# Two edge passes over a graph: dense batches start one group earlier, and ScalarE fetches part of the gathered rows

### Which function is being tuned?

```python
def _L0_gnn_ref(x, src, dst, edge_type, W_rel, W_self, b_conv, ...):   # N=12500, D=128, R=8, H=512
    xW = jnp.einsum('nd,rde->nre', x, W_rel)
    msg = xW[src, edge_type]                                  # 212500 edges
    agg = jax.ops.segment_sum(msg, dst, num_segments=n)
    h = agg + x @ W_self + b_conv
    h = jax.nn.gelu(_layernorm(h, ln1_g, ln1_b), approximate=False)
    x = x + h
    ff = _layernorm(x, ln2_g, ln2_b)
    ff = jax.nn.gelu(ff @ W1 + b1, approximate=False) @ W2 + b2
    return x + ff

def _L1_gnn_ref(x, edge_index, ...):                          # 4 heads of 32
    xt = (x @ W.T + bias).reshape(n, H, C)
    alpha = leaky_relu(alpha_src[row] + alpha_dst[col])       # then softmax over each node's edges
    out = jax.ops.segment_sum(xt[row] * alpha[..., None], col, num_segments=n)

h = jnp.maximum(_layernorm(x), 0.0); x = x + _L0_gnn_ref(h, src, dst, edge_type_8, ...)
h = jnp.maximum(_layernorm(x), 0.0); x = x + _L1_gnn_ref(h, edge_index, ...)
```

### Which lines change?

The dense batches are placed one group earlier (batch n behind group 4n+7). ScalarE gets a fourth side buffer and fetches the last piece of groups 16, 24, ..., 96 row by row: in the first pass 32 rows in each of four places between its index loads, in the second 16 rows behind each of eight groups. In the last batch the four last groups' sums and the turning of the index table change places with the dense parts.

```diff
+ACT_STEP = 8
+ACT_FIRST, ACT_LAST = 16, 96
+ACT_ROWS = 16
+FRONT = LAG * SLOTS - 1
...
+def by_act(g):
+    return ACT_FIRST <= g <= ACT_LAST and g % ACT_STEP == 0
...
 def by_rows(g):
+    return by_sync(g) or by_act(g)
...
-        line = sb("line", [1, 2, P], i32)
-        side = sb("side", [P, SIDES, XT])
+        line = sb("line", [1, 3, P], i32)
+        side = sb("side", [P, SIDES + 1, XT])
...
+            def act_rows(k, gr, lo, hi):
+                q = ACTED.index(gr)
+                if lo == 0:
+                    act.wait_ge(act_line, 16 * (k * len(ACTED) + q + 1))
+                    if k == 0 and q:
+                        act.wait_ge(agg_done, ACTED[q - 1] + 1)
+                    elif k and q:
+                        act.wait_ge(side_moved, MOVED.index(ACTED[q - 1]) + 1)
+                    elif k:
+                        act.wait_ge(agg_done, ACTED[-1] + 1)
+                    act_stop(act)
+                for p in range(lo, hi, ACT_ROWS):
+                    places = load_places(mybir.EngineType.Activation, k, line[0:1, 2, p:p + ACT_ROWS], ACT_ROWS)
+                    for j in range(ACT_ROWS):
+                        act.dma_start(row_into(k, SIDES, p + j), row_at(k, places[j])).then_inc(acted[k], 16)
+            def first_rows(gr):
+                for target in ACTED:
+                    if gr == target - 3:
+                        act_line_load(0, target)
+                    if 0 <= gr - (target - 2) < 4:
+                        act_rows(0, target, (gr - target + 2) * 32, (gr - target + 3) * 32)
+            def att_rows(gr):
+                for target in ACTED:
+                    if gr == target - 11:
+                        act_line_load(1, target)
+                    if 0 <= gr - (target - 10) < 8:
+                        act_rows(1, target, (gr - target + 10) * 16, (gr - target + 11) * 16)
...
             def quad_scalar(n, lo, last, own):
                 if not last:
-                    load_indices(n * SLOTS + (LAG + 1) * SLOTS)
+                    load_indices(n * SLOTS + FRONT + SLOTS)
+                    first_rows(n * SLOTS + FRONT + SLOTS)
...
                     next_indices(1, gr, (s + 1) % SLOTS, fetched(seat2, gr))
+                    att_rows(gr)
...
             def last_vector(n):
-                g = n * SLOTS + LAG * SLOTS
-                group_step(g, 0, True)
+                g = n * SLOTS + FRONT
+                group_step(g, g % 2, True)
                 self_add(n, QUAD)
                 self_add(n + 1, BLOCKS - AHEAD * QUAD)
                 quad_first(n, first_of(n))
                 quad_affine(n)
+                group_step(g + 1, (g + 1) % 2, True)
                 quad_second(n, first_of(n))
+                quad_third(n)
+                group_step(g + 2, g % 2, False)
+                quad_out(n, first_of(n))
                 turn_tables()
-                quad_third(n)
-                group_step(g + 1, 1, False)
-                quad_out(n, first_of(n))
-                group_step(g + 2, 0, False)
+                group_step(g + 3, (g + 1) % 2, False)
...
             def last_tensor(n):
-                g = n * SLOTS + LAG * SLOTS
+                g = n * SLOTS + FRONT
                 add_group(g)
                 self_tensor(n, QUAD)
                 pe.wait_ge(self_done, n + 1)
                 self_tensor(n + 1, BLOCKS - AHEAD * QUAD)
+                add_group(g + 1)
                 forward(n)
-                add_group(g + 1)
+                add_group(g + 2)
                 project(n)
-                add_group(g + 2)
+                add_group(g + 3)
```

More of the change, by code:

```diff
@@ L78, in use_of, with by_sync @@
     return 1 if g < SLOTS else (g - SLOTS + 1 - (seat(g) or SLOTS)) // SLOTS + 2
+def by_sync(g):
+    return g <= ROW_LAST and g % ROW_OF in ROW_AT
+def by_act(g):
+    return ACT_FIRST <= g <= ACT_LAST and g % ACT_STEP == 0
 def by_rows(g):
-    return g <= ROW_LAST and g % ROW_OF in ROW_AT
-ROWED = [g for g in range(GROUPS) if by_rows(g)]
+    return by_sync(g) or by_act(g)
+ROWED = [g for g in range(GROUPS) if by_sync(g)]
+ACTED = [g for g in range(GROUPS) if by_act(g)]
+MOVED = [g for g in range(GROUPS) if by_rows(g)]
 def pieces(g):
@@ L390, in build @@
         rowed = [[sem(f"rowed{k}_{i}") for i in range(SIDES)] for k in range(2)]
+        acted = [sem("acted0"), sem("acted1")]
+        act_line = sem("act_line")
         side_moved = sem("side_moved")
@@ L445, in load_x, with rows_there, load_places, row_at @@
             eng.dma_start(x_res[:, lo:hi, :], x[lo * P:hi * P, :].rearrange("(b p) d -> p b d", p=P)).then_inc(s_x[lo // WIDE], 16)
+        def rows_there(k, gr):
+            if by_act(gr):
+                return SIDES, (acted[k], 16 * P * (ACTED.index(gr) + 1))
+            b, there = side_of(ROWED.index(gr))
+            return b, (rowed[k][b], there)
+        table_bytes = [rel_table.rearrange("a d -> (a d)").bitcast(u8), xt_table.rearrange("a d -> (a d)").bitcast(u8)]
+        row_bytes = (4 * D, 4 * XT)
+        def load_places(engine, k, at, count):
+            _, places = nc.values_load_multi_w_load_instructions(
+                at, engines=[engine], min_val=0, max_val=(BLOCKS * P * R * row_bytes[0], BLOCKS * P * row_bytes[1])[k] - row_bytes[k],
+                skip_runtime_bounds_check_because="a place is a node of the inputs times the bytes of a row")
+            assert len(places) == count
+            return places
+        def row_at(k, place):
+            return table_bytes[k][bass.ds(place, row_bytes[k])].rearrange("(o b) -> o b", o=1)
+        def row_into(k, b, p):
+            return side[p:p + 1, b, 0:row_bytes[k] // 4].bitcast(u8)
         block = ctx.enter_context(nc.Block())
@@ L484, in _ @@
             sp.sem_inc(tables_ready[0], 1)
-            table_bytes = [rel_table.rearrange("a d -> (a d)").bitcast(u8), xt_table.rearrange("a d -> (a d)").bitcast(u8)]
-            row_bytes = (4 * D, 4 * XT)
             def load_line(k, m):
@@ L493, in fetch_rows @@
             def fetch_rows(k, m):
-                size = row_bytes[k]
                 b = m % SIDES
@@ L498, in fetch_rows @@
                 for p in range(0, P, LOADED):
-                    _, at = nc.values_load_multi_w_load_instructions(
-                        line[0:1, m % 2, p:p + LOADED], engines=[mybir.EngineType.SP], min_val=0, max_val=(BLOCKS * P * R * row_bytes[0], BLOCKS * P * row_bytes[1])[k] - size,
-                        skip_runtime_bounds_check_because="a place is a node of the inputs times the bytes of a row")
+                    places = load_places(mybir.EngineType.SP, k, line[0:1, m % 2, p:p + LOADED], LOADED)
                     for j in range(LOADED):
-                        sp.dma_start(side[p + j:p + j + 1, b, 0:size // 4].bitcast(u8),
-                                     table_bytes[k][bass.ds(at[j], size)].rearrange("(o b) -> o b", o=1)).then_inc(rowed[k][b], 16)
+                        sp.dma_start(row_into(k, b, p + j), row_at(k, places[j])).then_inc(rowed[k][b], 16)
             load_line(0, 0)
@@ L547, in _ @@
                 if m >= SIDES:
-                    sp.wait_ge(side_moved, m - SIDES + 1)
+                    sp.wait_ge(side_moved, MOVED.index(ROWED[m - SIDES]) + 1)
                 else:
-                    sp.wait_ge(agg_done, ROWED[len(ROWED) - SIDES + m] + 1)
+                    sp.wait_ge(agg_done, ROWED[m - SIDES] + 1)
                 fetch_rows(1, m)
@@ L763, in _, with act_line_load @@
             first_indices(0, range(SLOTS))
+            def act_line_load(k, gr):
+                q = ACTED.index(gr)
+                act.dma_start(line[0:1, 2, :], row_places[gr:gr + 1, k, :]).then_inc(act_line, 16)
+            def act_rows(k, gr, lo, hi):
+                q = ACTED.index(gr)
+                if lo == 0:
[23 more added lines that the diff above has]
+                        act_rows(1, target, (gr - target + 10) * 16, (gr - target + 11) * 16)
             def again_index(i, free):
@@ L786, in _ @@
             act_stop(act)
-            for gr in range(2 * SLOTS - 1, (LAG + 1) * SLOTS):
+            for gr in range(2 * SLOTS - 1, FRONT + SLOTS):
                 load_indices(gr)
@@ L838, in quad_scalar @@
                 if not last:
-                    load_indices(n * SLOTS + (LAG + 1) * SLOTS + 1)
+                    load_indices(n * SLOTS + FRONT + SLOTS + 1)
+                    first_rows(n * SLOTS + FRONT + SLOTS + 1)
                 first_gelu(n)
                 if not last:
-                    load_indices(n * SLOTS + (LAG + 1) * SLOTS + 2)
+                    load_indices(n * SLOTS + FRONT + SLOTS + 2)
+                    first_rows(n * SLOTS + FRONT + SLOTS + 2)
                 forward(n)
-                if not last and n < AHEAD - 2:
-                    load_indices(n * SLOTS + (LAG + 1) * SLOTS + 3)
+                if not last:
+                    load_indices(n * SLOTS + FRONT + SLOTS + 3)
+                    first_rows(n * SLOTS + FRONT + SLOTS + 3)
```

(27 more changed lines are left out.)

### What did one profiled run look like?

One profiled execution on the slowest core, in us unless ns is written; L12 is line 12 of the kernel. 1 busy time (PEld: TensorE's weight loads), 2 busy tenths in 40 slices (PEclk: granted clock), 3 DMA queues, 4 the chain that ended last, 5 costly groups with the idle time before them and its releaser, 6 DMA issues.

```text
span 4387.2 us, 66590 instructions
## 1 busy us (share of the span) xinstructions
PE 2471.2 (56%) x13797; PEld 2079.8 (47%) x13902; DVE 2539.8 (58%) x7085; ACT 851.8 (19%) x2937; POOL 3111.7 (71%) x3284
## 2 busy tenths in 40 slices
PE   8833444444444444444444666666666666666665
PEld 3332443344334333334334555556566555565555
DVE  7742343343434434344345777777777777777777
ACT  5400110111101111011112222222222222222222
POOL 2177777777777777777737777777777777777774
PEclk9966676777777777777676777777777777777877
DMA  9622222222222222222214222222222222222221
GB/s 319 255 54 54 59 64 60 61 62 59 64 59 62 62 59 64 59 62 62 58 38 114 56 59 61 59 59 61 59 62 59 59 62 59 62 59 59 61 58 45
DMA packets 187072, 314.55 MB, mean 72 GB/s; under 512 B 67132, under 2 KB 117910, under 8 KB 185977
## 3 DMA queue, kind: packets, MB, share of 16 engines
q0 software_dynamic: 104128, 216.79, 21.2%
q1 hardware_dynamic: 38907, 68.15, 4.5%
q10 hardware_dynamic: 43634, 25.41, 2.0%
HBM read 238.50 MB, written 71.59 MB: 71 GB/s over the span
## 4 chain that ended last, share of the span: by engine, by line
POOL 37%; issue 28%; PE 21%; DVE 9%; DMA 2%; ACT 2%; DVEq 0%; POOLq 0%; ACTq 0%; SPq 0%
POOL G L612 37%; PE bank L1696 9%; PE quad L1741 3%; PE quad L1747 2%; DMA xt_table<-w_all 2%; DVE A L1226 1%; PE quad L1736 1%; PE quad L1638 1%; PE bank L1638 1%; PE bank L1639 1%; PE quad L1639 1%; ACT w_all L822 1%; PE quad L1783 1%; DVE stats L183 1%; PE bank L1769 1%
## 5 line engine op out<-in xcount | busy, mean ns | idle before, releaser
L612 POOL DMA_INDIRECT G<-rel_table,idx x1611 | 1532.1, 951 | 637.5 <-issue 491.4
L612 POOL DMA_INDIRECT G<-xt_table,idx x1627 | 1539.8, 946 | 557.5 <-issue 557.5
L1828 PEld LDWEIGHTS quad<-ident,top 128*128 128x128 f32 x3328 | 581.6, 275 | 227.9 <-issue 227.4
L1828 PE MATMUL quad<-ident,top 128*128 128x128 f32 x3328 | 595.3, 362 | 146.7 <-DVEq L1430 146.7
L1191 DVE SCALAR_TENSOR_TENSOR agg<-bank,sel,agg 128x128 f32 x208 | 63.5, 346 | 995.9 <-PE bank L1696 980.4
L1859 PE MATMUL bank<-M,onehot 128*128 128x132 f32 x3328 | 438.4, 287 | 156.6 <-DVE M L1479 152.2
L1859 PEld LDWEIGHTS bank<-M,onehot 128*128 128x128 f32 x3328 | 404.2, 196 | 188.4 <-issue 188.4
L1696 PE MATMUL bank<-G,onehot 128*128 128x128 f32 x1638 | 270.4, 342 | 362.0 <-issue 349.4
L1696 PEld LDWEIGHTS bank<-G,onehot 128*128 128x128 f32 x1638 | 266.6, 259 | 366.5 <-issue 366.5
L1844 PE MATMUL bank<-Z,w_all 128*128 128x8 f32 x832 | 159.4, 320 | 373.4 <-issue 363.8
L881 ACT ACTIVATE M<-G,M 128x32 f32<-128x32 f32 x1664 | 363.8, 308 | 13.6 <-ACT M L876 0.4
(11 more groups left out here) (324 smaller groups left out, 3618.9 us busy)
## 6 DMA issues: line engine op xcount, KB each, us to landing
side<-rel_table SPq DMA_DIRECT2D x4736, 0.5 KB
side<-xt_table SPq DMA_DIRECT2D x4736, 0.5 KB
rel_table<-G SPq DMA_DIRECT2D x98, 512.0 KB, 3.5
G<-rel_table,idx POOLq DMA_INDIRECT x1627, 2.5
G<-xt_table,idx POOLq DMA_INDIRECT x1627, 7.0
xt_table<-w_all ACTq DMA_DIRECT2D x23, 264.0 KB
x_mid<-X ACTq DMA_DIRECT2D x23, 256.0 KB
out<-A ACTq DMA_DIRECT2D x23, 256.0 KB
```

Source lines behind the costliest of these rows:

```text
L612: g.indirect_dma_start(out=G[:, s, c, 0:width], out_offset=None, in_=table, in_offset=bass.IndirectOffsetOnAxis(ap=idx[:, s, c:c + 1], axi ...
L1828: ins = t.matmul(banks[j][:, hd * P:(hd + 1) * P], top[:, j, hd:hd + 1].to_broadcast([P, P]), ident[:, :], start=False, stop=(hd == HEADS ...
```

### How fast was the old version?

| | before |
|---|---|
| time, median of 3 | 4385.58 us (4385.05 to 4386.91) |
| profiled execution, its time / span | 4389.14 / 4387.2 us |
| PE, DVE, ACT, POOL busy | 56%, 58%, 19%, 71% of the span |
| q0 (GpSimd's gathers) | 104128 packets, 216.79 MB |
| chain that ended last | POOL 37%, issue 28%, PE 21%, DVE 9% |
| side fetches by SyncE | 4736 rows of 0.5 KB in each pass, 204.6 to 2096.5 us and 2330.4 to 4222.9 us |

### What was expected?

GpSimd's gathers were taken to set both passes: 4385.6 - 27.5 (22 gathers fewer) - 12 (last group added earlier where the passes meet) = 4346 us, range 4332 to 4372.

### Did it help?

Change in run time: -1.0%.

| | before | after |
|---|---|---|
| time, median (range) | 4385.32 us (4384.70 to 4386.91) | 4342.45 us (4341.02 to 4343.12) |
| profiled execution, its time / span | 4389.14 / 4387.2 us | 4343.06 / 4341.3 us |
| PE, DVE, ACT, POOL busy | 56%, 58%, 19%, 71% | 57%, 59%, 20%, 71% |
| q0 (GpSimd's gathers) | 104128 packets | 103424 packets |

The kernel is 42.9 us faster: ratio 0.990, 95% interval 0.9886 to 0.9914. The forecast was 4346 us.

The account below looks back on a forecast made before the run.

Parts of the forecast that it names:

- the number of gathers: Both passes: GpSimd issues gathers 1.25 us apart without waiting; 11 fewer in each pass save 27.5 us.
- The other chain: DVE, the next engine, still waits 1.8 us per group for gathered data, so gathers set both passes.
- The handover: Where the passes meet: last group added some 3 us after its last gather, saving 8 to 13 us, 12 taken.
- The fetches: On ScalarE: 16 rows block 6.4 us per attention group, still in time; first pass's 32 rows (13 us) fall into waits.
- The danger that was named: Two engines issuing rows slow each other by a tenth: three fetches take 169 us, time near 4650; chance of slower 0.10.

### Why was the prediction right?

**The main cause is the number of gathers.** GpSimd issues one gather every 1.25 us in both passes and waits for nobody, and the change takes 11 from each pass. With ScalarE's row fetches alone the kernel took 4360.84 us against 4388.38 on the same chip: 27.5 us (interval 20 to 34), where 22 gathers of 1.253 us make 27.6. The forecast had 27.5 us for it.

**The other chain was close, but behind.** The forecast took DVE's 1.8 us a group of waiting for gathered data as the room that the second pass has. It held: after the change DVE still waits 165.0 us for the data, against 184.7, and the fall, 19.7 us, is of the size of the 16.4 us by which the pass became shorter. By an estimate from these waits, some 150 gathers fewer (184.7 / 1.25) would use that room up; this was not tried.

**The handover gave the rest, partly by luck.** The forecast said that the last group would be summed some 3 us after its last gather instead of 13, because the last dense batch would be out of the way, and took 12 us for it (of 8 to 13). In the trace its sum starts at 2229.51, 3.1 us after the last gather at 2226.39, and the handover fell from 62.2 to 53.3 us: 8.9 us. The 3 us are right, but not for the reason given. The batch is not out of the way: its projection on PE lasts until 2229.7, and the sum starts as it ends, while the last gather has landed 2.5 us after its start. With the earlier batches alone the same projection ended sooner beside the gathers, and with ScalarE's 22 pieces left out altogether sooner still. The last gather and the last group's sum in these two kernels:

```profile
2241.72 0.94 POOL L676 DMA_INDIRECT G<-rel_table,idx  x1 [0.31 <-issue]
2242.76 4.76 PE L1773 MATMUL bank<-G,onehot 128*128 128x128 f32 x32
```

```profile
2230.89 5.30 PE L1773 MATMUL bank<-G,onehot 128*128 128x128 f32 x32
2231.60 0.94 POOL L676 DMA_INDIRECT G<-rel_table,idx  x1 [0.30 <-issue]
```

There the sum starts 1.0 us after the last gather and 0.7 us before it, and the handovers are 49.6 and 48.4 us. So what the earlier batches give here moves between 8.9 and 13.8 us with the moment at which that projection ends.

In the changed kernel the batch behind the last group's step takes longer as well, 45.2 us against 43.9 before; with the earlier batches alone it took 43.5. The rows of the batch in those two kernels, first the changed one, then the one with the earlier batches alone:

```profile
2252.66 3.78 PE L1818 MATMUL quad<-Y,w 128*128 128x512 f32 x4 [0.79 <-ACT Y L880]
...
2256.23 1.92 PE L1824 MATMUL quad<-w,w_all 128*128 128x128 f32 x8
...
2257.94 1.46 PE L1818 MATMUL quad<-Y,w 128*128 128x512 f32 x2
```

```profile
2265.96 3.37 PE L1818 MATMUL quad<-Y,w 128*128 128x512 f32 x4 [0.79 <-ACT Y L880]
...
2269.17 1.05 PE L1824 MATMUL quad<-w,w_all 128*128 128x128 f32 x8
...
2270.06 1.02 PE L1818 MATMUL quad<-Y,w 128*128 128x512 f32 x2
```

The same eight matmuls take 1.92 or 1.05 us, and at the third row the changed kernel is 1.2 us later behind its step than the other. In the changed kernel the granted clock was 0.50 of full speed (1.2 GHz) from 2251.4 to 2256.4 and 0.76 on average in the 5 us behind; in the same two stretches of the other's batch (from 2264.7 and from 2269.7) it was 0.59 and 1.00 (2.4 GHz). In both, PE had idled 16.6 us before the transposes that open this part; why the clock rose later in one is left open.

**A term the forecast did not have.** The change also puts the turning of the index table (two wide DVE instructions) behind the last dense batch, where GpSimd has issued all. Before, one gather stood beside them:

```profile
2239.67 1.88 DVE L1353 SCALAR_TENSOR_TENSOR nkey_all<-run_all,nkey_all 128x1664 bf16<-128x1664 bf16 x1
2240.02 3.32 POOL L642 DMA_INDIRECT G<-rel_table,idx  x1 [0.30 <-issue]
2241.47 1.05 DVE L1354 TENSOR_SCALAR idx_all<-idx_all 128x1728 int32<-128x1728 int32 x1
```

It took 3.32 us, 2.4 more than the usual 0.95. In the kernel with the row fetches alone, which turns the table at the old place, a gather there took 4.15 us; in the changed kernel and in the one with the earlier batches alone there is none so long. With the earlier batches alone the whole gain was 16.1 us (4372.25 us), near 12.6 us of handover plus this 2.4. In the changed kernel's medians 15.4 us (42.9 - 27.5) are left for everything but the gathers, where the forecast had 12: that difference of 3.4 us is why it ended at 4342.45 and not at 4346. Its own trace shows 11.3 of them (8.9 and 2.4); where the other 4 lie is not shown.

**The fetches cost ScalarE time, but the kernel none that shows.** The forecast put 16 rows at 6.4 us and 32 at 13, from SyncE's pace, and held that ScalarE's next result would still be in time. They took 5.4 and 12.4 us (means of the changed kernel's trace). The forecast called 3318.13 the end of ScalarE's index cast before; it is the start, 0.2 us earlier, which changes nothing. The timeline after, in the second pass:

```profile
3318.78 0.47 ACTq L819 DMA_DIRECT2D side<-xt_table  x1
3318.86 0.73 ACT L957 ACTIVATE M<-G,M 128x32 f32<-128x32 f32 x3
...
3319.70 0.19 ACT L793 CAST idx<-idx_all 128x16 uint32<-128x16 int32 x1
3319.99 4.13 ACTq L819 DMA_DIRECT2D side<-xt_table  x13
...
3324.62 0.60 ACT L943 ACTIVATE w_all<-bank 128x512 f32<-128x512 bf16 x1 [4.73 <-issue]
...
3327.63 1.78 PEld L1922 LDWEIGHTS bank<-Z,w_all 128*128 128x128 f32 x8 [3.67 <-issue]
```

Three of the 16 rows are issued while ScalarE's last activations still run, and ScalarE's copy of the hits then comes 4.7 us later than it could. It ends at 3325.22, 2.4 us before PE uses it. In the first pass 32 rows stand in front of a dense batch and hold up its first product by up to 14.5 us, but the batch has that much room between two group sums: with the pieces fetched and gathered as well, DVE waits 136 us more for that product and 148 us less for the group sums than with the earlier batches alone. Two more kernels bound the cost. With all 22 pieces fetched by ScalarE and gathered as well the kernel took 4375.04 us, 2.8 above the one with the earlier batches alone; in the traces those 2.8 us lie ahead of the first gather, and from there to the end both take the same to 0.1 us. With the 22 pieces left out altogether it took 4345.67 us, 42.7 us below the kernel before, where the changed kernel is 42.9 below.

The page of the profile could mislead here. In the changed kernel the chain that ended last holds ScalarE's DMA issues with 3% of the span, and its share of "issue" has fallen from 28% to 25%. All of them stand in the first pass, where the chain is followed back through the dense batches. The kernel that fetches the rows and gathers them too has the same 3%, and no time that goes with it: to stand in that chain is not yet to cost time.

**The danger that was named did not come.** The forecast's other side was that two engines which issue small DMAs would slow each other. SyncE's and ScalarE's row DMAs after (shortest, median, longest ns, first and last start):

```profile
L538 SPq DMA_DIRECT2D side<-rel_table x4736: 227/228/345, 204.1 to 2100.7; - x198
L538 SPq DMA_DIRECT2D side<-xt_table x4736: 227/228/416, 2300.6 to 4194.5; - x198
L819 ACTq DMA_DIRECT2D side<-rel_table x1408: 234/235/582, 448.0 to 2066.8; - x176
L819 ACTq DMA_DIRECT2D side<-xt_table x1408: 234/235/547, 2464.7 to 4157.5; - x176
```

SyncE's 37 fetches take 1896.6 and 1893.9 us, against 1891.8 and 1892.4 before: under 0.3%, not 10%. (The forecast's own figures, 169 us in place of 155, make 14 us for every eight groups and not 12, and with 13 of these in each pass 4710 us and not 4650; the sum has no part in the 4346.) But SyncE is as full as the forecast said: three fetches are 153.8 us, and eight groups now 155 (124 gathers of 1.25 us). The next piece has to come from another engine than SyncE.

**What stays open.** Of the profiled executions' 45.9 us, about 7 lie in a shorter mean distance of two gathers (1.2577 to 1.2537 us, without the one long gather's 2.4 us, and 1.2516 to 1.2499). It is the common distance that differs: its median is 1.252 us in both passes of the profiled execution before, 1.249 in those of the changed kernel and of three of the four others, and 1.250 in the one with the pieces left out. The kernels with one part of the change alone both have 1.249, so it does not go with either part; what sets it is not shown. Three thousandths over 3200 gathers are 10 us, about what executions of one kernel differ by (4353.60 to 4362.18 us with the row fetches alone), and the profiled execution before was itself 3.8 us above the median of its kernel. In the medians, where both parts of the change add up to 43.6 us and the whole to 42.9, there is no room for it.

### What carries over to other kernels?

When one engine issues its instructions at a fixed distance and waits for nobody, the time of the stage is a count, and an instruction moved to a queue with idle time is worth its full distance, as long as the next chain has room. Look first for the next chain's wait per period (here 1.8 us) and for the point at which the receiving engine's next result is used (here 8 us behind the place where the work went); where both were longer than what was moved, as here, no price could be measured. Where two such stages meet, the work between the last issue and the next first one counts in full, so whatever does not need the last data belongs ahead of it. Check then when the work moved ahead really ends: here it still decided when the last group was summed.

### What did the runs show of the hardware?

- A gather beside two wide DVE instructions between SBUF tensors took 3.32 and 4.15 us in place of 0.95, in the two kernels that have them side by side, and ended 0.8 us behind the second of them in both. Early in the first pass of all six kernels a gather beside one such instruction (1.9 us) took 2.32 us and ended 0.8 us behind it. In the kernel with the pieces left out a gather that had run for 0.7 of its 0.94 us when the first of the two began was not held up. The Trainium skill, "SBUF — State Buffer", section "SBUF: two separate sides", says that GpSimd cannot write the descriptors of its DMAs while DVE runs an instruction in a 2-port mode, and that it waits until that one is over. The traces agree in that no such gather ended before DVE's instruction did. They do not show the mode of an instruction, and that a mode of DVE is the cause was not tested apart.
- ScalarE issues a small DMA in 235 ns, SyncE in 228 ns (medians), and SyncE's fetches became less than 0.3% longer when ScalarE issued beside it. With their register moves thirteen on ScalarE took 4.13 us, 0.32 us each, and 97 on SyncE 38.58 us, 0.40 us each.
- ScalarE's queue issues DMAs while an activation of ScalarE runs: the row at 3318.78 above is issued beside the activations at 3318.86, and three of the 16 rows start before the last activation of the group has ended.
- In the records PE's granted clock was 0.50 of full speed behind 16.6 us without work, and eight matmuls of 128x128 took 1.92 us there against 1.05 us at the full clock.
